# Adding both token halves of a down tile to memory in one 512 KB transfer

## The edit

One transfer per tile carries both halves: 128 rows of 4 KB, 512 KB, from one of two buffers of 4 KB per partition (`YB`, and `IABS` with `IRUN` together). It is issued once both halves are copied. The first two tiles of a group both use the first buffer, the third uses the second, and from there they alternate. Semaphores and waits follow.

```diff
 def part_buffer(e):
-    return e % 2 if e % (2 * NC) < 4 else e % 4
+    p = (e // 2) % NC
+    return 0 if p < 2 else (p + 1) % 2

 def part_uses(e, b):
-    return sum(1 for k in range(e) if part_buffer(k) == b)
+    return sum(1 for k in range(0, e - e % 2, 2) if part_buffer(k) == b)
...
-        part = [YB[:, 0:HT], YB[:, HT:2 * HT], IABS[:].bitcast(F32), IRUN[:].bitcast(F32)]
-        ypart = lambda e: part[part_buffer(e)]
+        part = [YB[:], IM[:, 0:2 * T].bitcast(F32)]
+        ypair = lambda e: part[part_buffer(e)]
+        ypart = lambda e: ypair(e)[:, (e % 2) * HT:(e % 2 + 1) * HT]
...
-                            for k in (e, e + 1):
-                                h.wait_ge(d_acc[part_buffer(k)], 16 * (part_uses(k, part_buffer(k)) + 1))
+                            h.wait_ge(d_acc[part_buffer(e)], 16 * (part_uses(e, part_buffer(e)) + 1))
                             h.dma_start(out=islot(j), in_=resd[j]).then_inc(d_rl[j], 16)
...
                     if part_uses(e, b) > 0:
                         h.wait_ge(d_acc[b], 16 * part_uses(e, b))
-                    if b == 2:
+                    if b == 1:
                         h.wait_ge(i_run, (g + 2) * (NC - 1))
-                    if b == 3:
                         h.wait_ge(i_inv, g + 2)
                     h.activation(ypart(e), psD(e)[:], Act.Copy, scale=Y_SCALE).then_inc(dn_cp, 1)
...
-                for e in range(LAST):
-                    j, hf = (e // 2) % NC, e % 2
-                    if e >= 2 * NC and j == 0 and hf == 0:
-                        for b in range(4):
+                for e in range(0, LAST, 2):
+                    j = (e // 2) % NC
+                    if e >= 2 * NC and j == 0:
+                        for b in range(2):
                             h.wait_ge(d_acc[b], 16 * part_uses(e, b))
-                    h.wait_ge(dn_cp, e + 1)
-                    h.dma_start(out=resd[j][:, hf * HT:(hf + 1) * HT], in_=ypart(e),
-                                accum_op=Alu.add).then_inc(d_acc[part_buffer(e)], 16)
+                    h.wait_ge(dn_cp, e + 2)
+                    h.dma_start(out=resd[j], in_=ypair(e), accum_op=Alu.add).then_inc(d_acc[part_buffer(e)], 16)
```

More of the change, by code:

```diff
@@ L218, in build_program @@
         d_w = [[sem(f"d_w{s}{i}") for i in range(2)] for s in range(2)]
-        d_acc = [sem(f"d_acc{i}") for i in range(4)]
+        d_acc = [sem(f"d_acc{i}") for i in range(2)]
         d_rl = [sem(f"d_rl{j}") for j in range(NC)]
@@ L583, in inter_abs @@
                         if g >= 2:
-                            h.wait_ge(d_acc[3], 16 * part_uses((g - 1) * 2 * NC, 3))
+                            h.wait_ge(d_acc[1], 16 * part_uses((g - 1) * 2 * NC, 1))
                         dst = IRUN
@@ L589, in inter_abs @@
                         if t == 1 and g >= 2:
-                            h.wait_ge(d_acc[2], 16 * part_uses((g - 1) * 2 * NC, 2))
+                            h.wait_ge(d_acc[1], 16 * part_uses((g - 1) * 2 * NC, 1))
                         dst = IABS
```

## The computation

```python
x = layernorm(x + attn(x))            # linear attention with memory, one head of D = 128
gate = mx_linear(x, w_gate)           # H = 2048 -> I = 8192, both operands quantized
up = mx_linear(x, w_up)               #   in blocks of 32 with a shared exponent
inter = silu(gate) * up
y = mx_linear(inter, w_down)          # I = 8192 -> H = 2048
x = layernorm(x + y)
```

## The kernel as it stood

| what | value |
|---|---|
| median of 3 runs | 1913.27 us |
| profiled execution: time, span of its slowest core | 1916.03 us, 1914.5 us |
| TensorE matmul, busy | 1540.3 us (80%) |
| VectorE, busy | 1667.3 us (87%) |
| ScalarE, busy | 1104.9 us (58%) |
| DMA queue of the adds (q0) | 13824 packets, 25.17 MB |
| adds issued from YB and from IM | 54 and 42, 256 KB each |

### One profiled run, no edit

One profiled execution on the slowest core, in us unless ns is written; L12 is line 12 of the kernel. 1 busy time (PEld: TensorE's weight loads), 2 busy tenths in 40 slices (PEclk: granted clock), 3 DMA queues, 4 the chain that ended last, 5 costly groups with the idle time before them and its releaser, 6 DMA issues.

```text
span 1914.5 us, 22209 instructions; the slowest of 8 cores (1905.3 to 1914.5 us)
## 1 busy us (share of the span) xinstructions
PE 1540.3 (80%) x6705; PEld 693.5 (36%) x6836; DVE 1667.3 (87%) x1949; ACT 1104.9 (58%) x852; POOL 200.0 (10%) x164
## 2 busy tenths in 40 slices
PE   3668269999898888899988888999888878877760
PEld 1443124444343333344334333444333433332320
DVE  2848879999999999778999997789999989977758
ACT  4724607677566666567666666666666656544420
POOL 0000000000000000221000001210000012226670
PEclk7789699999999999999999998999999989998885
DMA  8901403444333333798333337994433359962104
GB/s 285 309 30 45 170 6 132 143 148 149 113 129 127 124 127 135 165 213 188 132 132 132 132 132 155 205 212 131 126 127 126 130 121 250 241 200 88 46 0 176
DMA packets 57573, 274.53 MB, mean 143 GB/s; under 512 B 6896, under 2 KB 7792, under 8 KB 32368
## 3 DMA queue, kind: packets, MB, share of 16 engines
q1 hardware_dynamic: 43632, 247.94, 39.4%
q0 software_dynamic: 13824, 25.17, 8.9%
HBM read 231.15 MB, written 41.94 MB: 143 GB/s over the span
## 4 chain that ended last, share of the span: by engine, by line
PE 35%; DVE 24%; issue 21%; ACT 9%; DMA 7%; SPq 2%; DVEq 1%; ACTq 0%; POOLq 0%; another core or an unknown queue 0%; POOL 0%
PE bank L511 12%; PE bank L513 12%; PE bank L533 7%; ACT ABS L560 6%; DVE WQ L816 5%; DMA WST<-wdA 4%; DVE Y L808 3%; DVE ABS L760 2%; DVE Y L797 2%; DVE ABS L755 2%; DMA INTER<-xprev 1%; DVE INTER L1179 1%; DVE INTER L890 1%; DVE INTER L1177 1%; DMA WST<-wuA 1%
## 5 line engine op out<-in xcount | busy, mean ns | idle before, releaser
L511 PE MATMUL bank<-XQ,WQ 128*128 128x512 bf16 x1945 | 750.7, 386 | 92.8 <-DVE WQ L816 90.5
L513 PE MATMUL bank<-XQ,WQ 128*128 128x512 bf16 x1943 | 749.4, 386 | 3.0 <-DVE WQ L816 1.1
L563 ACT ACTIVATE WST<-WST 128x2048 bf16<-128x2048 uint16 x192 | 469.6, 2492 | 0.0
L797 DVE SCALAR_TENSOR_TENSOR Y<-WST,WINV 128x2048 f16<-128x2048 f32 x192 | 444.1, 2316 | 2.6 <-ACT WST L563 0.6
L560 ACT ACTIVATE ABS<-WST 128x2048 bf16<-128x2048 bf16 x192 | 363.7, 1901 | 52.8 <-DMA WST<-wdA 33.6
L533 PE MATMUL bank<-IQ,WQ 128*128 128x512 bf16 x1504 | 349.0, 391 | 46.5 <-DVE WQ L816 43.3
L511 PEld LDWEIGHTS bank<-XQ,WQ 128*128 128x128 bf16 x1984 | 196.7, 99 | 347.9 <-issue 127.6
L513 PEld LDWEIGHTS bank<-XQ,WQ 128*128 128x128 bf16 x1984 | 196.6, 99 | 235.3 <-issue 14.8
L572 ACT ACTIVATE INTER<-bank 128x512 f32<-128x512 f32 x128 | 76.3, 597 | 311.1 <-PE bank L513 285.7
L816 DVE TENSOR_TENSOR WQ<-Y,WEM 128x4096 bf16<-128x4096 f16 x96 | 220.8, 2300 | 22.5 <-DVE Y L808 21.3
L533 PEld LDWEIGHTS bank<-IQ,WQ 128*128 128x128 bf16 x1536 | 152.2, 100 | 239.5 <-issue 72.7
(11 more groups left out here) (142 smaller groups left out, 1182.6 us busy)
## 6 DMA issues: line engine op xcount, KB each, us to landing
WST<-wgA SPq DMA_DIRECT2D x64, 1024.0 KB, 5.2
WST<-wuA SPq DMA_DIRECT2D x64, 1024.0 KB, 5.6
WST<-wdA SPq DMA_DIRECT2D x64, 1024.0 KB, 6.9
resd<-YB POOLq DMA_DIRECT2D x54, 256.0 KB, 8.8
resd<-IM POOLq DMA_DIRECT2D x42, 256.0 KB, 7.9
INTER<-xprev SPq DMA_DIRECT2D x16, 512.0 KB, 13.1
INTER<-xown SPq DMA_DIRECT2D x16, 512.0 KB, 14.5
resd<-INTER SPq DMA_DIRECT2D x16, 512.0 KB, 7.8
```

Of the source, the lines that this page charges most:

```text
L511: h.matmul(psG(n, hf)[:], wq[:, c * 128:(c + 1) * 128], xs, start=(c == 0), stop=(c == NC - 1))
L513: mm = h.matmul(psU(n, hf)[:], wq[:, 2048 + c * 128:2048 + (c + 1) * 128], xs, start=(c == 0), stop=(c == NC - 1))
L563: h.activation(lobf(wtile(v, i)), lo16(wtile(v, i)), Act.Copy, scale=STICKY).then_inc(w_stk, 1)
L797: h.scalar_tensor_tensor(Y16[:, i * 2048:(i + 1) * 2048].rearrange("p (c m) -> p c m", m=128), wtile(v, i).rearrange("p (c m) -> p c m", m ...
```

## Timing with the edit

The edit hardly moved the run time (-0.48%).

The changed kernel takes 1902.85 us (median of 6 runs) against 1913.7 us for the kernel before in the same comparison; one slow run of each is left out of the ratio, which is 0.9952, 95% interval 0.9929 to 0.9974. By the ratio that is 9.2 us less (5.0 to 13.6). The profiled execution took 1899.59 us; its slowest core is core 0, span 1898.1 us (before: core 4, 1914.5 us).

A forecast was written before the change was run, and what follows sets the result against it. Down units were taken as bound by DMA and TensorE side by side. From 1914.5 us, 4 us gained in the first two stages, none in the third, less 0 to 1 us of waiting per stage: 1909 us, 1899 to 1919.

The forecast's parts named there:

- TensorE loses time only where a weight load is late: Down stages: 73 matmuls instead of 92 between 820 and 840 us, 130 instead of 138 between 1200 and 1230.
- half the packets of the adds: Adds in the three down stages: halving their packets was to save 10 to 20% of their cost, 1 us or so per unit.
- 13.5 us of 13.9: Per down unit: weights and four adds ask some 13.5 us of DMA, its 64 matmuls 13.9 us at best pace.
- most of an add's cost stays with its bytes: Adds, 1.77 us each: per byte twice a weight load's cost, so most was expected to remain despite fewer packets.
- some 13 us of matmuls missing in the first two stages: First two down stages: TensorE's missing matmuls were valued at about 13 us.
- a third: First two down stages: the share of the missing matmuls' 13 us counted on as gain, 4 us.
- The third stage: Third down stage: was to keep its pace, VectorE being busy 29.5 of 30 us.
- The wait at a stage's start: Start of each down stage: the second tile waits for the whole first pair, costing 0 to 1 us per stage.
- The way to be slower: Third down stage: adds of 14 us or more stall ScalarE about 1 us in each of 8 units, giving 1921 us.

## Review

### Why the prediction was right, and for a wrong reason

The forecast was 1909 us, 1899 to 1919, with 0.45 for faster, the largest of the three chances. The time, 1902.85 us, lies inside and on that side. The gain forecast was some 4 us; measured were 9.2 (5.0 to 13.6). That the number held was luck in part: the saving that was to bring the gain did not bring it, and another effect of the same edit did. What held is that TensorE loses time only where a weight load is late: ScalarE's waits for weight loads in the first stage fell from 3.9 to 11.3 us, by core, to 0 to 1.0.

- **Main cause.** The change holds the add of a tile's first half back until the second half is copied. Doing that alone in the kernel before, by one changed wait of GpSimd, with its four buffers, 256 KB transfers and 2 KB rows, gave the whole gain: 1902.17 us, ratio 0.9943 (0.9922 to 0.9965) against 0.9952 (0.9929 to 0.9974) for the change.
- **Where it acts.** A unit's 2 MB of weights come in two loads. From one second load to the next runs a loop: the load, ScalarE's and VectorE's work on it, and the division that frees the next buffer, in all the load plus 5.65 us. A unit on TensorE is 14.1 to 14.3 us. On core 0, before, the early add was sent 2.6 us ahead of such a load, which took 9.72 us; in the changed kernel the first tile's add is sent at 809.48 us, just behind the load at 809.0, and the load takes 7.6 us:

```profile
802.36 0.86 POOL L1191 DMA_DIRECT2D resd<-YB  x1 [5.99 <-ACT YB L603]
809.48 1.83 POOL L1191 DMA_DIRECT2D resd<-IM  x1 [6.26 <-ACT IM L603]
```

```profile
L290 SPq DMA_DIRECT2D WST<-wdA x1: 327/327/327, 809.0 to 809.0; - x1
...
DMA to landing us min/median/max: 7.6/7.6/7.6
```

At 9.7 us the loads set the pace, at 7.6 us TensorE does; by these numbers the change of hands is estimated at 14.2 - 5.65, about 8.5 us. Over eight cores and the first two stages the second loads took 9.3 us before (median, 79 of 112 above 8.5) and 7.1 after (8 of 112). The add at 802.36 us shows where an add may go: it is 2.3 us ahead of the unit's first load, which took 8.1 us, and nothing waited for it, since that load has the 4.4 us until the second to spare. Holding back the first tile of each unit alone brought both TensorE-bound stages to 120.3 and 120.9 us (before: 124.6 and 123.9; changed: 120.0 and 120.7), the second tile alone to 123.5 and 121.4. Why an add ahead of a load costs it more than one just behind is not shown by any run here.
- **The step that failed** is "half the packets of the adds", counted as 1 us less DMA per unit. The adds' queue did fall from 8.9% to 8.3% of the span, less than the 10 to 20% of its time that was forecast; but with 2 KB rows and two transfers, both sent at the end of the tile, it stood at 9.2% and the kernel took 1900.17 us, ratio 0.9941. Neither the row length nor the number of transfers carries the gain. The prediction added up what the DMA engines had to do in a unit (13.5 us of 13.9) and did not ask in which order it reached them. That most of an add's cost stays with its bytes was right: with 64 bytes of each row and as many packets as before, the queue's share was 3.2%.
- **The term that was mis-sized.** Of some 13 us of matmuls missing in the first two stages, a figure that the rows shown do not add up to, "a third" was counted. With 64 bytes added per row instead of 2 KB, in the kernel before, the stages took 120.4 and 121.0 us, as in the changed kernel: once TensorE sets the pace a faster load gives nothing more, so the change closed the whole gap and not a third of it. The two stages gave 4.6 + 3.2 = 7.8 us, and the stretches behind them, which the prediction left out, 2.1 + 2.6 = 4.7 us in the profiled executions; a load sent off late in a stage (10.21 us at 868.48 us) already serves the unit behind it.
- **The third stage** was to keep its pace, VectorE being busy 29.5 of 30 us. Nearly so: 139.3 us became 137.8, and with next to no adds it was 138.0.
- **The wait at a stage's start** was to cost 0 to 1 us. In the first stage ScalarE waited 4.7 us for adds (median of the cores; before 4.5), and its next work then waited 0.7 to 2.0 us for VectorE (before 0.3 to 1.9). On core 0 of the changed kernel:

```profile
777.71 1.09 ACT L603 ACTIVATE YB<-bank 128x512 f32<-128x512 f32 x2 [4.42 <-DMA resd<-YB]
780.25 3.71 ACT L561 ACTIVATE ABS<-WST 128x2048 bf16<-128x2048 bf16 x2 [1.45 <-DVE AM L773]
```

- **The way to be slower**, two buffers that no longer cover a unit if 512 KB take 14 us or more, came only in part. The 11.8 us and 15.6 us that it started from are not the adds' alone: that row counts the loads that read the sums back as well. By the line that issues them, the adds of the third stage on core 0 took, before (256 KB) and after (512 KB):

```profile
DMA to landing us min/median/max: 5.9/9.9/11.8
```

```profile
DMA to landing us min/median/max: 5.6/9.1/11.3
```

On no core did one of 512 KB take 14 us (the longest 13.3; medians 7.6 to 11.2, before 8.8 to 10.7). From 1555 us on ScalarE did wait for adds, 0 to 9.5 us by core, where before it did not wait at all, but the stage took 137.8 or 137.9 us on every core.

The Trainium skill's page "DMA: Bandwidth & Descriptors" says in "Queues, rings and completion order" that a DMA engine takes turns between the queues that have work for it, a packet at a time. It follows, though this page of the Trainium skill does not say so, that a transfer under way in one queue slows a load in another. The traces agree in the outcome: the second weight loads took 9.5 us (median) with an add sent between a unit's two loads, 7.1 in the changed kernel with none there, and 5.1 with adds of 64 bytes per row; the size of a turn is not shown by any run here.

### What to carry to other kernels

When two streams share the DMA engines and one of them is waited for, look at the order in which their transfers are issued before counting bytes or packets: write the loop that the waited load closes, its other terms and the pace of the engine beside it, and you have an estimate of the landing time above which it costs anything (here 8.5 us). A transfer that nobody waits for can be held back behind the load by one wait, without new buffers. And when a change bundles size, count and moment, test each alone; the cheapest part may be the whole of it. Before a landing time goes into a sum, see which transfers its row counts.

### What the runs showed of the hardware

The busy share of the adds' queue follows its packets little, if at all. On the slowest cores 6912 and 13056 packets of the same 25.17 MB both took 8.3% when one transfer carried a tile, and with two transfers per tile it was 9.1% with 7680 packets and 8.6 to 9.2% with 13824. The cores of one run differ by as much (7.6 to 8.7% with 6912 packets, 8.3 to 9.2% with 13056). So neither a row of 4 KB instead of 2 KB nor the count of packets can be priced from this share, as the prediction did. The same page of the Trainium skill, in "Bandwidth", advises batching transfers to 1 MiB and more. No add here was that large; from 256 to 512 KB the larger transfer brought no time of its own, since the first stage took 120.1 us with two transfers per tile and 120.0 with one.
